# One program for setup and projection, x loaded ahead of the context, expert-weight bounds from sums of squares

## The chip, the cores and the metric

The kernel runs on one core of a Trainium2 chip. The metric is the device time of one launch in microseconds, as the median of several runs. The clock that is quoted is the one granted to TensorE in the records of the trace.

## The reference

A transformer block on a batch of 32 sequences of 128 tokens with 256 channels: cross attention with 16 heads of 16 channels, then a feed-forward layer with 8 experts, of which each token uses two.

```python
def _L0_xattn_ref(query, key, value, Wq, Wk, Wv, Wo):
    ...
    qb = proj_blocks(query, Wq)      # (x @ W.T), heads, blocks of 64 positions
    kb = proj_blocks(key, Wk)
    vb = proj_blocks(value, Wv)
    ...
    scores = jnp.einsum('bhpqd,bhpkd->bhpqk', qg, kg) * scale
    attn = jax.nn.softmax(scores, axis=-1)
    ob = jnp.einsum('bhpqk,bhpkd->bhpqd', attn, vg)
    ...
    return out @ Wo.T

def _L0_ffn_ref(x, gate_w, w1, w2):
    probs = jax.nn.softmax(x @ gate_w, axis=-1)
    topw, topi = jax.lax.top_k(probs, TOP_K)
    topw = topw / topw.sum(axis=-1, keepdims=True)
    ...
    def body(acc, params):
        w1_i, w2_i, cw = params
        h = jax.nn.gelu(x @ w1_i, approximate=False)
        return (acc + cw[..., None] * (h @ w2_i), None)
    ...
x = x + _L0_xattn_ref(_layernorm(x, axis=-1), ctx_1024, ctx_1024, L0_xattn_Wq, L0_xattn_Wk, L0_xattn_Wv, L0_xattn_Wo)
x = x + _L0_ffn_ref(_layernorm(x, axis=-1), L0_ffn_gate_w, L0_ffn_w1, L0_ffn_w2)
```

## The kernel before, in words

Matrix products run in 16-bit floats. Each f32 operand is scaled by a power of two and split into a high and a low f16 part; a product is three matmuls (high-high, high-low, low-high). The scales come from the largest absolute value of each tensor, which must be known before the first split.

The program is a row of blocks (`with nc.Block()`); a block ends at a barrier over all engines. Inside one, each engine runs its own list of instructions in order and meets the others at semaphores. There is no scheduler: the order on an engine is the order of the code.

1. Setup. SyncE (SP) issues the transfers in this order: the four attention weights and the gate weight, the context in four quarters (`ctx_in`), x in four quarters (`x_in`). VectorE (DVE) takes the largest value of the weights (L247, L250) and of the context (four times L254, then L257), GpSimd (POOL) reduces over the partitions (L236), `pow2_scales` (L188 to L191) makes powers of two, ScalarE (ACT) and DVE split the attention weights (L295, L274).
2. Projection, eight groups of four sequences. `groups` calls `body` for group -1, then 0 to 7; in the body of group g an engine works on the projections of g, on the inputs of g+1 (`nx`), and DVE on the layer-norm statistics of g+2. ACT normalises x (L498, L502), POOL makes the low part (L476), TensorE (PE) transposes (L572, L580), ACT copies the transposed x (L524) and takes the high part of the context (L517), which DVE completes (L432). PE projects Q and K (L552, twelve matmuls each) and V (L588); ACT and DVE split the results (L510, L426, L536, L445); SP stores them (L374, L378). Beside that SP loads `w1` and `w2` of one expert a group (L357) and DVE takes their largest value (L394, twice a group): `largest`. At the end of the stage the scales of the experts are made (L456 to L464).
3. Attention, 64 units (`units`; eight heads of one sequence each). SP loads Q and K of the unit three ahead (`stacks`, L664, L667) and V of the sequence of the present unit (`values`, L674).
4. Second layer norm and routing logits, then the list building: DVE counts and ranks the experts, and builds a sorted token list in 32 steps (L1216, L1218), which PE sums (L1264). Meanwhile SP loads the first two experts by size (`load_rank`, L1149), and ACT takes the high part of the first (`weights_hi`, eight pieces, L1132). DVE takes its low part (L1137) at the start of the next block.
5. Experts: 71 tiles of 128 tokens (L1339 gathers, L1369, L1396, L1418); then the results are combined.

A detail of POOL: a `partition_all_reduce` stands behind a configuration instruction (an ISA row, MODIFY_POOL_CONFIG in the trace), and so does the first `tensor_tensor` that follows it.

## Time and profile before

| | us |
|---|---|
| median of 3 runs | 927.75 (926.48 to 928.71) |
| the profiled execution, its own time | 926.19 |
| its span | 924.5 |
| setup block | 0 to 27.7 |
| projection block | 27.7 to about 152 |
| attention block | about 152 to 360 |
| routing logits | 360 to 411 |
| list building | 411 to about 449 |
| experts and combination | about 449 to 924.5 |

The span runs from the first to the last instruction of the profiled execution. The clock row of the profile shows TensorE at full clock in most of setup, projection and attention, and at half of it from 361 to 474 us.

### The profile page before, as it was taken

The page shows a single profiled execution, that of the slowest core. Times are in us where ns is not written, and L with a number is a line of the kernel's source. Part 1 is how long each engine was busy: PE and PEld are TensorE (multiplying, and loading weights), DVE is VectorE, ACT ScalarE, POOL GpSimd, SP SyncE. Part 2 cuts the span into 40 slices and gives each one's busy share as a digit, 9 for nine tenths or more (in the row PEclk, how much of TensorE's full clock was granted, in tenths as well). Part 3 has the DMA queues.
Part 4 walks back from the last instruction along what each step waited for, and adds up shares of the span by engine and source line. Part 5 has one row for each costly group of instructions (what it writes and reads, how often), then busy time and mean ns, then how long its engine had stood idle before and what let it go on. Part 6 is the DMA issues. An engine that isn't in the chain of part 4 may idle for free. (4 is left out here: it accounts for less than half of the span.)

```text
span 924.5 us, 26895 instructions
## 1 busy us (share of the span) xinstructions
PE 712.6 (77%) x9768; PEld 620.3 (67%) x9769; DVE 635.3 (69%) x1645; ACT 460.5 (50%) x720; POOL 357.7 (39%) x324
## 2 busy tenths in 40 slices
PE   1287773999999994433399999999999999999920
PEld 1154442888888883331288989898989898989910
DVE  5479985799999996779656656565656565453547
ACT  0577751988888882642144444443444444333300
POOL 0122202788888884410223333332323333332200
PEclk9999995999999995555599999999999999999965
DMA  9768883434343430225477111111111111111059
GB/s 302 243 209 293 287 287 111 94 88 93 90 90 92 91 71 12 103 69 182 142 245 259 47 45 46 40 49 34 49 40 43 45 41 45 40 51 34 25 183 362
DMA packets 124576, 108.00 MB, mean 117 GB/s; under 512 B 57741, under 2 KB 112015, under 8 KB 124528
## 3 DMA queue, kind: packets, MB, share of 16 engines
q1 hardware_dynamic: 117712, 89.68, 31.1%
q0 software_dynamic: 6816, 17.71, 6.1%
q8 instruction: 26, 0.43, 0.2%
q14 instruction: 22, 0.18, 0.1%
HBM read 77.73 MB, written 30.54 MB: 117 GB/s over the span
## 5 line engine op out<-in xcount | busy, mean ns | idle before, releaser
L1462 ACT ACTIVATE phase_region<-bank,zero,s_pre 128x512 f32<-128x512 f32 x142 | 110.4, 778 | 225.0 <-PE bank L1396 225.0
L1396 PE MATMUL bank<-phase_region,expert_weights 128*128 128x128 f16 x3408 | 205.3, 220 | 2.1 <-ACT phase_region L1454 2.1
L1418 PE MATMUL bank<-expert_weights,phase_region 128*128 x1704 | 205.6, 279 | 0.2
L1396 PEld LDWEIGHTS bank<-phase_region,expert_weights 128*128 x3408 | 199.1, 98 | 4.5 <-issue 2.5
L1418 PEld LDWEIGHTS bank<-expert_weights,phase_region 128*128 128x128 f16 x1704 | 167.4, 100 | 23.3 <-issue 1.3
L1348 POOL DMA_INDIRECT expert_out<-beside_region,attn_weights x71 | 72.0, 1014 | 269.9 <-DVE beside_region L1473 258.4
L715 POOL TENSOR_TENSOR phase_region<-phase_region 128x1024 f16<-128x1024 f32 x64 | 136.4, 2132 | 27.7 <-ACT phase_region L834 19.2
L1487 DVE TENSOR_SCALAR phase_region<-phase_region,s_hid 128x512 f16<-128x512 f32 x142 | 69.0, 486 | 90.6 <-ACT phase_region L1462 90.2
L1489 DVE SCALAR_TENSOR_TENSOR phase_region<-phase_region,s_hid 128x512 f16<-128x512 f32 x142 | 106.7, 751 | 5.1
L1339 POOL DMA_INDIRECT beside_region<-x_split,attn_weights x71 | 70.8, 997 | 69.2 <-issue 66.5
L757 DVE TENSOR_REDUCE bank<-bank 128x8 f32<-128x512 f32 x128 | 85.0, 667 | 18.0 <-ACT beside_region L828 13.7
L815 ACT ACTIVATE phase_region<-bank,pbias,s_attn 128x512 f32<-128x512 f32 x128 | 91.1, 757 | 1.1 <-POOL phase_region L715 0.5
L1473 DVE COPY beside_region<-bank 128x256 f32<-128x256 f32 x71 | 30.2, 425 | 85.4 <-PE bank L1418 85.4
L871 PE MATMUL bank<-phase_region 128*128 128x128 f16 x512 | 66.2, 223 | 0.7 <-ACT beside_region L828 0.6
L834 ACT ACTIVATE phase_region<-phase_region 128x1024 f16<-128x1024 f32 x64 | 66.5, 1040 | 0.0
L872 PE MATMUL bank<-beside_region 128*128 128x128 f16 x512 | 65.7, 222 | 0.0
L1454 ACT ACTIVATE phase_region<-bank 128x512 f16<-128x512 f16 x71 | 41.8, 588 | 39.7 <-PE bank L1369 39.7
L552 PE MATMUL bank<-phase_region,attn_weights 128*128 128x512 f16 x192 | 45.4, 388 | 12.5 <-DVE beside_region L445 10.5
L1132 ACT ACTIVATE expert_weights<-expert_weights,to_fp_scale (+1 forms) x64 | 45.1, 717 | 14.8 <-DMA expert_weights<-in_L_ffn_w_dram 14.8
L871 PEld LDWEIGHTS bank<-phase_region 128*128 128x128 f16 x512 | 49.5, 99 | 4.0 <-ACT beside_region L828 1.2
L884 PE MATMUL bank<-beside_region,phase_region 128*128 128x34 f16 x1536 | 48.8, 178 | 2.8 <-POOL phase_region L715 2.8
L1137 DVE SCALAR_TENSOR_TENSOR expert_weights<-expert_weights,to_fp_scale (+1 forms) x64 | 47.2, 748 | 5.5 <-ACT expert_weights L1132 4.5
(181 smaller groups left out, 1030.1 us busy)
## 6 DMA issues: line engine op xcount, KB each, us to landing
expert_weights<-in_L_ffn_w_dram SPq DMA_DIRECT2D x32, 1024.0 KB, 6.2
qk_split<-beside_region SPq DMA_DIRECT2D x64, 128.0 KB
phase_region<-qk_split SPq DMA_DIRECT2D x64, 128.0 KB, 2.4
expert_weights<-expert_out SPq DMA_DIRECT2D x8, 1024.0 KB, 13.3
v_split<-beside_region SPq DMA_DIRECT2D x8, 544.0 KB, 4.5
beside_region<-v_split SPq DMA_DIRECT2D x64, 68.0 KB, 2.3
expert_weights<-in_ctx_dram SPq DMA_DIRECT2D x4, 1024.0 KB, 10.5
residual<-in_x_dram SPq DMA_DIRECT2D x4, 1024.0 KB, 11.9
```

The lines of the kernel that those rows point to most:

```text
L715: nc.gpsimd.tensor_tensor(ph[:, pr.h, 1], prob[pr.h], ph[:, pr.h, 0], ALU.subtract)\
L757: nc.vector.tensor_reduce(mxu[:, n * HH:(n + 1) * HH], psb[S0 + n][:, :].rearrange("p (g k) -> p g k", k=BLK), AX.X, ALU.max)\
L815: nc.scalar.activation(prob[h][:, n * 512:(n + 1) * 512], psb[ST0 + n][:, :], ACT.Exp, bias=pbias[:, :], scale=s_attn[:, :]).then_inc(exp_ ...
L834: nc.scalar.activation(ph[:, pr.h, 0], prob[pr.h], ACT.Copy).then_inc(p_hi, 1)
L871: nc.tensor.matmul(o, QK[un.r][:, 1, hd, :], QK[un.r][:, 0, hd, :], start=True, stop=False)
L1339: nc.gpsimd.indirect_dma_start(out=xg[t % XG], out_offset=None, in_=xs[:, :], in_offset=bass.IndirectOffsetOnAxis(ap=list_token[:, t:t + 1 ...
L1348: nc.gpsimd.indirect_dma_start(out=ys[:, :], out_offset=bass.IndirectOffsetOnAxis(ap=list_row[:, t:t + 1].bitcast(U32), axis=0), in_=ysb[t ...
L1396: last = nc.tensor.matmul(psb[tile.par * NQ + q][:, (f % SQ) * SLOTS:(f % SQ + 1) * SLOTS], w1_tile(e, a, c, f), xT[:, tile.par, 2 * s + c ...
L1418: last = nc.tensor.matmul(psb[4 + tile.par][:, 0:E], hid[:, tile.par, s, f, :], w2_tile(e, a, f), start=(n == 0), stop=(n == len(OUTPUT_TE ...
L1462: nc.scalar.activation(gel[:, q], psb[tile.par * NQ + q][:, :], ACT.Gelu, bias=zero1[:, :], scale=s_pre[:, :]).then_inc(gel_done, 1)
L1487: nc.vector.tensor_scalar(hi, gel[:, q], s_hid[:, :], None, ALU.mult).then_inc(h_hi, 1)
L1489: nc.vector.scalar_tensor_tensor(lo, gel[:, q], s_hid[:, :], hi, ALU.mult, ALU.subtract)\
```

## The change

Setup and projection become one block. x's first quarter is loaded ahead of the context, the other three behind it. The weight scales (columns 0 to 4) are made on their own, and the context's scale in column 5 later, by a second `partition_all_reduce` that POOL runs between the splits of group 0 and group 1. ACT copies x ahead of the context for group 0. The expert weights leave the projection stage: SP loads all 16 matrices in the attention stage, one every fourth unit, in the order `stacks`, `weight`, `values`. In the list building ACT squares each matrix in place and sums it along the row (`accum_out`); the power of two made from the largest sum's root replaces the one made from the largest value. DVE makes the scales after the last list step, and ACT's eight `weights_hi` wait for them. `load_rank(0)` waits for two squares, `load_rank(1)` for all sixteen. `combine_coef` is now made behind the scales.

```diff
-        CTX, WQ, WK, WV, WO, WG, W1, W2 = 4, 0, 1, 2, 3, 5, 6, 7
+        CTX, WQ, WK, WV, WO, WG, W1, W2 = 5, 0, 1, 2, 3, 4, 6, 7
...
             @block.sync
             def _(sp):
-                def weight(w, m, gr):
-                    sp.dma_start(
-                        WSF[:, bass.ds((m * NX + gr.g) * CH + PIECE, CH)].rearrange("p (c n) -> p c n", n=w.shape[2]),
-                        w[bass.ds(gr.g, 1)].rearrange("a (c p) n -> p (a c) n", p=P)).then_inc(w_ld[gr.par], 16)
+                for n, w in enumerate((wq, wk, wv, wo)):
+                    sp.dma_start(wst[:, n], w.rearrange("(c p) n -> p c n", p=P)).then_inc(weights_in, 16)
+                sp.dma_start(gst, gate_w.rearrange("(c p) n -> p c n", p=P)).then_inc(gate_in, 16)
+                load_x(0)
+                for q in range(4):
+                    sp.dma_start(ctx_all[:, q * QB * E:(q + 1) * QB * E].rearrange("p (b e) -> p b e", e=E),
+                                 ctxt[q * QB:(q + 1) * QB].rearrange("b s e -> s b e")).then_inc(ctx_in[q], 16)
+                for q in range(1, 4):
+                    load_x(q)
...
                 def body(gr):
-                    if nx.exists():
-                        if gr.o >= 1:
-                            sp.wait_ge(amx_done, g * 2)
-                        weight(w1, 0, nx)
-                        sp.wait_ge(c_T, nx.g + 1)
-                        weight(w2, 1, nx)
...
             @block.vector
                     if gr.exists():
-                        largest(gr, 0)
...
-                    if gr.exists():
-                        largest(gr, 1)
...
                 statistics(Group(0, 0))
+                dve.wait_ge(w_gmax, 1)
+                link = pow2_scales(dve, 0, 5, wchain, None)
+                dve.sem_inc(w_scaled, 1)
...
                 factors(Group(0, 0))
+                ctx_largest(0)
...
+                for q in range(1, 4):
+                    ctx_largest(q)
+                dve.wait_ge(cmax_done, 4)
+                nc.vector.tensor_reduce(absmax[:, CTX:CTX + 1], cmax, AX.X, ALU.max).then_inc(ctx_absmax, 1)
+                dve.wait_ge(ctx_gmax, 1)
+                link = pow2_scales(dve, CTX, CTX + 1, cchain, None)
+                dve.sem_inc(ctx_scaled, 1)
...
             @block.gpsimd
+                pool.wait_ge(w_absmax, 2)
+                nc.gpsimd.partition_all_reduce(gmax[:, 0:5], absmax[:, 0:5], P, bass.bass_isa.ReduceOp.max)\
+                    .then_inc(w_gmax, 1)
...
                         nc.gpsimd.tensor_tensor(xhs[:, 1], xh, xhs[:, 0], ALU.subtract).then_inc(xh_split, 1)
+                    if gr.o == -1:
+                        pool.wait_ge(ctx_absmax, 1)
+                        nc.gpsimd.partition_all_reduce(gmax[:, CTX:CTX + 1], absmax[:, CTX:CTX + 1], P,
+                                                       bass.bass_isa.ReduceOp.max).then_inc(ctx_gmax, 1)
...
             @block.scalar
+                        parts = (ctx_hi, x_copy) if nx.o >= 1 else (x_copy, ctx_hi)
...
+                    if un.exists() and un.o % 4 == 0:
+                        weight(un)
...
-            if rank >= 1:
+            if rank == 0:
+                sp.wait_ge(squared, 2)
+            else:
+                sp.wait_ge(squared, 2 * NX)
                 sp.wait_ge(w_in, rank * 32)
...
+                dve.wait_ge(squared, 2 * NX)
+                nc.vector.tensor_reduce(absmax[:, W1:W2 + 1], norms.rearrange("p (m n) -> p m n", m=2), AX.X, ALU.max)\
+                    .then_inc(w_norm, 1)
+                dve.wait_ge(e_gmax, 1)
...
+                act.wait_ge(w_ld, 2 * NX * 16)
+                for e in range(NX - 1, -1, -1):
+                    for m in range(2):
+                        w = WSF[:, (2 * e + m) * CH:(2 * e + m + 1) * CH]
+                        nc.scalar.activation(w, w, ACT.Square, accum_out=norms[:, m * NX + e:m * NX + e + 1]).then_inc(squared, 1)
+                act.wait_ge(scaled, 1)
                 for k in range(CHUNKS):
                     weights_hi(act, 0, k)
```

On POOL, at the start of the program. Before: the setup block's reduction (L236), then, in the projection block, the copy of the context (L473) and the first two splits (L476).

```order
L236 ISA
L236 ISA gmax<-absmax 128x6 [waits A_absmax_done,A_consts_done]
L210 UNCONDITIONAL_BRANCH
L466 UNCONDITIONAL_BRANCH [waits barrier_Pool_Activation_PE_DVE_SP_gather]
L473 COPY phase_region<-expert_weights 128x1024
L476 ISA
L476 TENSOR_TENSOR phase_region<-phase_region 128x1024 [waits B_xh_hi]
L473 COPY phase_region<-expert_weights 128x1024 [waits B_c_T]
L476 TENSOR_TENSOR phase_region<-phase_region 128x1024 [waits B_xh_hi]
```

The same place after the change (L403 and L419 are the two reductions, L413 the copy, L416 the split).

```order
L403 ISA
L403 ISA gmax<-absmax 128x5 [waits A_w_absmax]
L413 COPY phase_region<-expert_weights 128x1024 [waits A_ctx_in0]
L416 ISA
L416 TENSOR_TENSOR phase_region<-phase_region 128x1024 [waits B_xh_hi]
L419 ISA
L419 ISA gmax<-absmax 128x1 [waits A_ctx_absmax]
L413 COPY phase_region<-expert_weights 128x1024 [waits B_c_T]
L416 ISA
L416 TENSOR_TENSOR phase_region<-phase_region 128x1024 [waits B_xh_hi]
```

Between the two splits there are now a reduction and two more configuration instructions; the second reduction is at the same time the one that the context's scale waits for.

On DVE, the end of a group's body in the loop of the projection stage. Before, with the second `largest` (L394) between the statistics (L409) and the factors (L414, L416), and the first one at the head of the next body:

```order
L409 BN_AGGR bn_mv<-bn_st 128x2 x3
L394 ISA [waits B_w_ld1]
L394 ISA
L394 TENSOR_REDUCE phase_region<-expert_weights 128x1
L414 RECIPROCAL rstd<-std 128x4 [waits B_sd_done]
L416 SCALAR_TENSOR_TENSOR neg_mean_rstd<-bn_mv,rstd 128x4 [waits B_rstd_done]
L445 SCALAR_TENSOR_TENSOR beside_region<-bank,beside_region 128x16x16 [waits B_v_hi]
```

After the change:

```order
L311 BN_AGGR bn_mv<-bn_st 128x2 x3
L316 RECIPROCAL rstd<-std 128x4 [waits B_sd_done]
L318 SCALAR_TENSOR_TENSOR neg_mean_rstd<-bn_mv,rstd 128x4 [waits B_rstd_done]
L344 SCALAR_TENSOR_TENSOR beside_region<-bank,beside_region 128x16x16 [waits B_v_hi]
L344 SCALAR_TENSOR_TENSOR beside_region<-bank,beside_region 128x16x16 x3
```

The factors now follow the statistics with nothing between them.

On ACT, the list building block. Before, the exponentials of the gate (L1241) and the first expert's high parts (L1132):

```order
L1241 ACT_TABLE_LOAD
L1241 ACTIVATE phase_region<-phase_region,zero,s_gate 128x32 [waits E_rchain]
L1132 ACTIVATE expert_weights<-expert_weights,to_fp_scale 128x512 [waits E_w_in]
L1132 ACTIVATE expert_weights<-expert_weights,to_fp_scale 128x512 x7
L1151 UNCONDITIONAL_BRANCH
```

After, with the sixteen squares (L1245) and a wait for the scales:

```order
L1240 ACT_TABLE_LOAD
L1240 ACTIVATE phase_region<-phase_region,zero,s_gate 128x32 [waits E_rchain]
L1245 ACTIVATE expert_weights,phase_region<-expert_weights 128x2048 [waits C_w_ld]
L1245 ACTIVATE expert_weights,phase_region<-expert_weights 128x2048 x15
L1113 ACTIVATE expert_weights<-expert_weights,to_fp_scale 128x512 [waits E_w_in,E_scaled]
L1113 ACTIVATE expert_weights<-expert_weights,to_fp_scale 128x512 x7
L1135 UNCONDITIONAL_BRANCH
```

The high parts moved behind the squares and behind a wait for DVE.

## Rows read from the trace of the kernel before

**Rows 1.** Busy time by stretch: PE, PEld, DVE, ACT, POOL, granted clock, DMA share, GB/s

```profile
0.00:27.70 27.70, 3.65 (x16) 3.29 (x17) 16.15 (x25) 3.71 (x5) 1.60 (x12) 1.00 0.98 309
27.70:152.00 124.30, 85.77 (x576) 53.75 (x576) 94.20 (x186) 78.52 (x145) 25.35 (x17) 0.96 0.72 246
152.00:360.00 208.00, 185.04 (x3392) 160.44 (x3392) 177.01 (x548) 163.98 (x257) 169.13 (x136) 0.94 0.37 83
```

**Rows 2.** Setup's reductions of the context (L254): min/median/max ns, first and last start

```profile
L254 DVE TENSOR_REDUCE phase_region<-expert_weights x4: 2285/2286/2286, 10.2 to 19.2; 128x1 f32<-128x2048 f32 x4
```

**Rows 3.** Timeline of the projection's start: start, length, engine, instruction, [idle before]

```profile
27.75 1.28 ACT L488 ACT_TABLE_LOAD   x1 [1.51 <-PEq L210]
...
37.57 2.11 POOL L476 TENSOR_TENSOR phase_region<-phase_region 128x1024 f16<-128x1024 f32 x1 [8.76 <-issue]
...
56.38 1.19 ACT L536 ACTIVATE beside_region<-bank 128x256 f16<-128x256 f32 x4
```

**Rows 4.** ACT's groups in 27.7 to 152: busy us, mean ns, idle before

```profile
L510 ACT ACTIVATE beside_region<-bank 128x512 f16<-128x512 f32 x32 | 17.2, 591 | 9.2 <-DMA qk_split<-beside_region 7.0 <-PE bank L552 2.1
L498 ACT ACTIVATE phase_region<-residual,neg_mean_rstd,rstd 128x256 f32<-128x256 f32 (+1 forms) x32 | 16.6, 588 | 8.2 <-DVE neg_mean_rstd L416 8.2
...
L502 ACT ACTIVATE phase_region<-phase_region 128x1024 f16<-128x1024 f32 x8 | 8.5, 1057 | 0.3
```

**Rows 5.** DVE's groups in the same stretch

```profile
L394 DVE TENSOR_REDUCE phase_region<-expert_weights 128x1 f32<-128x2048 f32 (+1 forms) x16 | 36.4, 2275 | 0.1
L426 DVE SCALAR_TENSOR_TENSOR beside_region<-bank,beside_region 128x512 f16<-128x512 f32 x32 | 20.4, 685 | 12.0 <-ACT beside_region L510 11.8
...
L432 DVE SCALAR_TENSOR_TENSOR phase_region<-bank,to_fp_scale,phase_region 128x512 f16<-128x512 f32 x16 | 11.2, 741 | 4.4 <-ACT phase_region L517 4.4
L404 DVE BATCH_NORM_STATS2 bn_st<-residual 128x6 f32<-128x256 f32 (+1 forms) x32 | 11.1, 409 | 0.0
```

**Rows 6.** POOL's configuration ahead of the projection's first split: ns, starts

```profile
L476 POOLq MODIFY_POOL_CONFIG  x2: 11/11/11, 28.8 to 28.9; - x2
```

**Rows 7.** The same ahead of the attention's first split

```profile
L715 POOLq MODIFY_POOL_CONFIG  x2: 11/11/11, 159.4 to 159.4; - x2
```

**Rows 8.** Timeline: the attention's first two splits on POOL

```profile
166.28 4.22 POOL L715 TENSOR_TENSOR phase_region<-phase_region 128x1024 f16<-128x1024 f32 x2 [6.92 <-issue]
```

**Rows 9.** Timeline of the projection from 119 us on

```profile
119.20 1.19 ACT L536 ACTIVATE beside_region<-bank 128x256 f16<-128x256 f32 x4
...
121.54 2.07 ACT L498 ACTIVATE phase_region<-residual,neg_mean_rstd,rstd 128x256 f32<-128x256 f32 x4 [1.15 <-DVE neg_mean_rstd L416]
...
131.30 1.21 ACT L536 ACTIVATE beside_region<-bank 128x256 f16<-128x256 f32 x4 [1.22 <-PE bank L588]
...
136.70 1.09 ACT L510 ACTIVATE beside_region<-bank 128x512 f16<-128x512 f32 x2 [4.19 <-DMA qk_split<-beside_region]
...
141.89 4.68 PE L588 MATMUL bank<-attn_weights,phase_region 128*128 128x256 f16 x24 [5.03 <-DVE beside_region L426]
...
146.61 1.22 ACT L536 ACTIVATE beside_region<-bank 128x256 f16<-128x256 f32 x4 [6.10 <-PE bank L588]
```

**Rows 10.** Timeline of the attention stage: V's loads, and TensorE's use of V

```profile
248.31 1.27 SPq L674 DMA_DIRECT2D beside_region<-v_split  x2
...
255.57 0.76 PE L884 MATMUL bank<-beside_region,phase_region 128*128 128x34 f16 x24
```

**Rows 11.** V's loads in the page's part on DMA issues: count, KB each, us to landing

```profile
beside_region<-v_split SPq DMA_DIRECT2D x64, 68.0 KB, 2.3
```

**Rows 12.** Timeline of the list building and of the next block's start

```profile
412.10 0.41 ACT L1241 ACTIVATE phase_region<-phase_region,zero,s_gate 128x32 f32<-128x32 f32 x1
...
427.32 5.01 ACT L1132 ACTIVATE expert_weights<-expert_weights,to_fp_scale 128x512 f16<-128x512 f32 x8 [14.81 <-DMA expert_weights<-in_L_ffn_w_dram]
...
444.68 0.74 DVE L1222 TENSOR_TENSOR phase_region<-phase_region 128x568 f32<-128x568 f32 x1
...
448.83 5.39 DVE L1137 SCALAR_TENSOR_TENSOR expert_weights<-expert_weights,to_fp_scale 128x512 f16<-128x512 f32 x8 [0.56 <-PEq L1151]
```

More of the change, by code:

```diff
@@ L512, in body @@
                     if nx.exists():
[L513 to L526 removed]
+                        parts = (ctx_hi, x_copy) if nx.o >= 1 else (x_copy, ctx_hi)
+                        for part in parts:
+                            part(gr, nx)
                     if gr.next(2).exists():
@@ L540, in body @@
                         last.then_inc(v_hi, 1)
+                act.wait_ge(eps_set, 1)
                 deviation(Group(0, 0))
+                act.wait_ge(w_scaled, 1)
+                for n in range(4):
+                    act.wait_ge(weights_T, n + 1)
+                    nc.scalar.activation(WT[:, 0, n].rearrange("p c n -> p (c n)"), psb[4 + n][:, :], ACT.Copy,
+                                         scale=sc[:, n:n + 1]).then_inc(weights_hi, 1)
                 groups(act, body)
@@ L546, in _ @@
             def _(pe):
+                pe.wait_ge(ident_done, 2)
+                pe.wait_ge(weights_in, 64)
+                for n in range(4):
+                    for oc in range(EC):
+                        for ic in range(EC):
+                            last = nc.tensor.transpose(psb[4 + n][:, ic * E + oc * P:ic * E + (oc + 1) * P],
+                                                       wst[:, n, oc, ic * P:(ic + 1) * P], identf[:, :])
+                    last.then_inc(weights_T, 1)
                 def project(bank0, w, src):
@@ L1107, in build @@
         iota8 = iot[:, 0:NX]
+        norms = carve(2 * NX, F32)
         HB = B // 2
```

237 lines of the change are left out of this document (103 added, 134 removed).

## The prediction

> **What bounds the kernel now.** I read the stages first [rows 1]. In setup the DMA engines are busy 0.98 of the time: weights, context and x stream in, and the engines wait for them. In the projection stage DVE is the busiest of the elementwise engines (94.2 of 124.3 us), TensorE has 85.8, the DMA share is 0.72. In attention TensorE, DVE, ACT and POOL all have between 164 and 185 of 208 us, so little there waits, and the DMA share is 0.37. The change touches the first two stretches, the attention's transfers and the list building; the experts' part, more than half the span, keeps its instructions.
>
> Then I followed who waits for whom. Setup: the four context reductions take 2.29 us each and start 3.0 us apart, from 10.2 to 19.2 us; that is the rate at which 1 MB quarters land [rows 2]. So the context, which comes first, holds everything until 22 us, and x until the next block at 27.75 [rows 3]. Projection: I take as the mark of a group its first V copy on ACT (L536). Group 0 has it at 56.38 [rows 3], group 5 at 119.20, group 6 at 131.30, group 7 at 146.61 [rows 9]. A full period is thus (119.20 - 56.38) / 5 = 12.56 us, and the last one 15.31. Inside a period ACT waits 1.15 us for DVE's factors [rows 9], which in DVE's queue stand behind a maximum over expert weights of 2.28 us [rows 5]. The last group has two more waits: 4.19 us for stores of Q to land, which queue behind 2 MB of expert weights, and a V product that takes 4.68 us after 5.03 us of idling [rows 9].
>
> **The start: the block boundary and the order of loads.** With x's quarter in the context's old place it is there at 10.2, the context's quarters at 13.2, 16.2, 19.2 and 22.2 [rows 2]. DVE's statistics take 4 x 0.41 [rows 5] and small steps, to 12.1. ACT's table load is 1.28 us [rows 3] and now stands behind the wait for those statistics, so the standard deviation is there at 13.7, the factors at 14.3. DVE then does one context reduction (to 16.6), the gate and four weight splits (3.3 us, estimated as four at 0.69, the mean of L426 [rows 5], and the gate's two), then the three other reductions, 6.9 us: 27.0 with the last small one. Were POOL free, its reduction and DVE's scale chain would end at about 28.3.
>
> POOL isn't free, and this is the step on which I choose. POOL's configuration instruction itself takes 11 ns, but the first split came long behind it: configured at 28.8, started at 37.57, 8.7 us [rows 3, 6]; configured at 159.4, started at 166.28, 6.9 us, where the row puts 6.92 us of idling down to no releaser [rows 7, 8]. In both cases the work before had been a partition reduction; splits that follow splits show no such gap. I read it as a switch between two sets of POOL routines that costs 6.9 to 8.7 us, paid from the instruction on. Before, the switch to the reduction was always made long ahead. After, the order is copy, switch, split, switch, reduction, copy, switch, split. The copy ends at 14.3 (13.2 plus 1.0). Switch one: 14.3 + 8.7 = 23.0, where the split's input is ready at about 19.3; I take 8.7, the row with a saturated DMA, since here the loads run until 31. Split 2.1: 25.1. Switch two, 8.7: 33.8. Reduction and three small DVE steps, 1.1: the context's scale at 34.9, against 28.3 with POOL free. Bounds: 6.9 both times gives 31.3; a hidden switch 28.3. Switch three, 35.3 to 42.2 or 44.0, hides behind the path below.
>
> The Trainium skill (GPSIMD Engine Reference, section 2.1 Instruction dispatch) says that the first call to a freshly loaded kernel pays an instruction-memory load of about 6 us without a visible instruction. The trace agrees in kind and shows more, 6.9 and 8.7. By the page's figure the scale would come at about 29.5 and the kernel at about 908.5.
>
> From the scale at 34.9 to the first V copy of group 0, in order: two high parts of the context on ACT 1.3 (taken as long as the pair of L426), two low parts on DVE 1.4, statistics of group 1 and the small steps behind them (aggregate, root, factors) 2.7, x normalised 2.1, its high part 1.0, high parts of Q and K 2.2, the last low parts 1.3, the next context's low parts 1.4, the next statistics and the root 2.2; sum 15.6 (means of [rows 4, 5], two of a kind overlapping by 0.1). That gives 50.5. Q's product, from 29 on, and K's, from 37.7 on, are done before ACT comes to them. Against 56.38 it is **5.8 us saved**; I take 5.5, as V's product after an idle stretch may run at half rate. Range 3.5 to 12.3 (scale at 28.3, other terms kept).
>
> **The loop.** Without the two maxima the factors are ready when ACT ends its V copies. ACT then gains the 1.15 us less handoff, and DVE, which now also takes V's low parts at once, frees K's banks earlier. Following one period link by link, from V copy to V copy: V copies 1.2, x normalised and its high part 3.1, Q's and K's high parts 2.3 (K's product ends at 5.45 and sets them), low parts of K 1.3, of the context 1.4, statistics 1.4, aggregation and root 0.7: 11.35 us before rounding. The DMA engines lose 2 MB a period, so store waits go too. Five periods save 5 x (12.56 - 11.35) = 6.0, the sixth, without statistics, 12.10 - 10.75 = 1.35: **7.4 us**. Bounds 5 and 8.
>
> **The tail.** Without weights ahead of them the stores land earlier: the last period loses its 4.19 us wait in part, since K's product (5.45 after the mark) sets the pace then. V's product starts at 7.95; at 2.4 GHz its 24 x 256 columns take 2.6 us and a little, at 1.2 the 4.68 of the row. So I expect 10.75 us at the full rate, 12.6 at half: against 15.31 it is 2.7 to 4.6, and I take **3.5**. The scale chain of the experts at the end ran beside the last store of V; its removal is worth nothing.
>
> **Attention.** Sixteen 1 MB transfers at one every fourth unit. At 3.0 us each [rows 2] V's loads, issued behind one, come 3 us later; they are issued from 248.31 on, in 1.3 us, and used at 255.57 [rows 10]; with 2.3 us to land [rows 11] that leaves 3.7 us. K and Q are loaded three units ahead. I cost it at 0, bounds 0 and 3. If that cover were gone each transfer would stall TensorE for what is over. The switch ahead of the first split is gone too, as POOL comes with the right routines: at most 1.2 us, I take 0.5 saved, as TensorE and ACT are near full there as well.
>
> **The list building.** ACT squares sixteen matrices from 412.5 on [rows 12]. A row for 2,048 elements doesn't exist. 1,024 take 1.06 [rows 4], 512 back to back 5.01 / 8 = 0.63 [rows 12]; so 512 more cost 0.43, and 2,048 cost 1.06 + 0.86 = 1.9: 16 x 1.9 = 30.4, end 442.9. Bounds: 1.75 (overlap) and 2.3 (the accumulator costs extra; twice 1.06 plus 0.2), 440.5 to 449.3. DVE's list steps end at 444.5, as two coefficient steps left their front. So DVE is last by 1.6 us and the squares hide; beyond 2.0 us each they don't. The Trainium skill (ScalarE: Activation LUTs, Rules for kernel authors) has 0.3 us and 0.83 ns an element for each activation, 2.0 us here. By it the squares end at 444.5, a tie with the list, and the sum stays.
>
> What isn't hidden: from 444.5 a reduction, POOL's (0.6 with both handoffs; its switch was made at the block's start), five chained DVE steps 1.05, scales at 446.3; then ACT's eight high parts, 5.0 [rows 12], 451.3. DVE's own way: four small steps and two coefficients, 1.1, then the 3.6 us that were there, 451. The next block's DVE work started at 448.83 [rows 12], 0.56 after the end of this one; now at 451.9. **3.0 us lost**, bounds 2.6 and 7. The second expert's load starts at 443 instead of 428 and lands at about 451, still ahead of the next block's third load.
>
> **The sum.** 5.5 + 7.4 + 3.5 + 0.5 - 3.0 = 13.9 us less. The profiled execution took 926.19 (span 924.5), which gives 912.3; the median of the runs is 1.6 above it, 927.75, which gives **914 us**.
>
> **The rivals.** (a) The switches of POOL cost little in the start: then the scale is there at 28.3 to 31.3 and 3.6 to 6.6 us more are saved: 907 to 910. For it: the 8.7 us case lay under the heaviest DMA traffic. Against: 6.9 was seen at light traffic too. The page of the Trainium skill named above would put the time here. (b) Less is gained: squares of 2.3 us (4.8 us more on the path), or a period that stays near 12 because another wait takes the maximum's place: 917 to 923. (c) Slower: the expert weights starve the attention's loads. If a 1 MB transfer delays V's or the scores' loads by d beyond the 3.7 us of slack, it costs 16 x d; from d = 0.87 us on the gain is gone. With d = 1.5 it is 914 + 24 = 938. For it: packets there are small (0.37 of DMA time for only 83 GB/s, [rows 1]) and would queue behind large ones. Against: 3.0 us is a whole transfer's time. (d) The change does nothing that matters: the start is paid back by switches and the list stage, 926 to 930.
>
> **How the numbers follow.** My forecast (911 to 917) has 0.46, (a) 0.22, (b) 0.19, (c) 0.09, (d) 0.04. Time 914; the range reaches into (a) and most of (b): 906.5 to 921. Differences under 0.2% can't be told from no change here. Faster 0.88, same 0.03, slower 0.09.
>
> **What would show it.** The mark of group 0 near 50.5 (56.4 less 5.8); POOL's second reduction starting at 32 to 34, with unexplained idling before it; periods of 11.3 to 11.4; a last one under 13; the block's end 16 us earlier; squares of 1.9 us; the high parts of the first expert starting right behind the scales, and 3 us more from the first list step to the next block. I'd be wrong if the reduction follows its input at once, if attention takes over 209 us, or if the squares pass 2.0 us.

## The result: 5 us of the 14 forecast

Ten runs of the changed kernel have a median of 923.13 us (919.40 to 929.82), the ten of the kernel before beside them 928.88; the ratio is 0.9947, 95% interval 0.9933 to 0.9962. So it is faster, by about 5 us, and the time is above the forecast range (906.5 to 921). The profiled execution took 923.27 us, its span is 921.6; before it was 926.19 and 924.5 [rows 1]. The two profiles differ by 2.9 us, the medians by 5.8: the profiled execution of the changed kernel lies at its median, that of the kernel before 2.7 us below its own. So the stages compared below add up to 2.9 us and not to 5.8.

### The profile page after: what moved, and what is told of

Its sections match the earlier page's. It is cut to its first block and busy times, and to the rows that moved or that the text cites. A ratio compares the mean times of both kernels' runs of the same rounds, so it can differ in the third digit from the quotient of the medians.

```text
span 921.6 us, 26904 instructions
## 1 busy us (share of the span) xinstructions
PE 714.5 (78%) x9768; PEld 621.6 (67%) x9769; DVE 602.9 (65%) x1635; ACT 489.1 (53%) x751; POOL 358.1 (39%) x325
## 5 line engine op out<-in xcount | busy, mean ns | idle before, releaser
L849 PE MATMUL bank<-phase_region 128*128 128x128 f16 x512 | 66.9, 225 | 0.4 <-ACT beside_region L806 0.4
L836 PE MATMUL bank<-phase_region 128*128 128x128 f16 x512 | 41.3, 226 | 17.3 <-DMA phase_region<-qk_split 16.9
L1380 PE MATMUL bank<-identh,beside_region 128*128 128x128 f16 x284 | 28.3, 223 | 31.4 <-issue 16.6
```

The lines of the kernel that those rows point to most:

```text
L849: nc.tensor.matmul(o, QK[un.r][:, 1, hd, :], QK[un.r][:, 0, hd, :], start=True, stop=False)
```

## The profile after

By stretch, as in [rows 1]: busy time of PE, PEld, DVE, ACT, POOL, then granted clock, DMA share, GB/s. There is no setup block any more. The second stretch ends about where the loop does, the third with the attention stage.

```profile
0.00:27.70 27.70, 5.25 (x24) 4.63 (x25) 13.14 (x32) 7.00 (x11) 3.16 (x14) 0.80 0.99 313
27.70:138.40 110.70, 85.48 (x568) 52.68 (x568) 62.80 (x159) 72.94 (x138) 23.93 (x16) 0.92 0.38 124
138.40:346.40 208.00, 180.69 (x3346) 158.41 (x3346) 174.11 (x538) 164.75 (x257) 167.99 (x134) 0.96 0.78 164
```

DVE lost a third of its work in the loop, and the DMA share moved from the loop to the attention stage, 0.37 to 0.78. Next the marks: ACT's first V copy of a group (L486 here, L536 before) for groups 0, 5, 6 and 7, and the last V product (compare [rows 3, 9]).

```profile
52.26 1.22 ACT L486 ACTIVATE beside_region<-bank 128x256 f16<-128x256 f32 x4 [0.69 <-PE bank L555]
...
109.15 1.19 ACT L486 ACTIVATE beside_region<-bank 128x256 f16<-128x256 f32 x4
...
120.02 1.21 ACT L486 ACTIVATE beside_region<-bank 128x256 f16<-128x256 f32 x4 [1.23 <-PE bank L555]
...
128.08 4.16 PE L555 MATMUL bank<-attn_weights,phase_region 128*128 128x256 f16 x24 [2.50 <-DVE beside_region L327]
...
132.28 1.21 ACT L486 ACTIVATE beside_region<-bank 128x256 f16<-128x256 f32 x4 [5.57 <-PE bank L555]
```

The period is (109.15 - 52.26) / 5 = 11.38 us, the last one 12.26. By group 7 the kernel is 14.3 us ahead (146.61 before). The splits of the attention stage on POOL, first and last start, in the page of before and of after:

```profile
L715 POOL TENSOR_TENSOR phase_region<-phase_region x64: 2121/2132/2142, 166.3 to 348.8; 128x1024 f16<-128x1024 f32 x64
```

```profile
L693 POOL TENSOR_TENSOR phase_region<-phase_region x64: 2122/2132/2140, 150.9 to 344.2; 128x1024 f16<-128x1024 f32 x64
```

From the first to the last split it took 182.5 us, and it takes 193.3: of a lead of 15.4 us, 4.6 are left. From here on "the attention stretch", or "the stretch", is this distance. The next rows are TensorE's waits in the stage: us in total, times, longest. The wait of 11.3 us is that for the stage's first load, which took 11.2 before.

```profile
PE bank L836 <- DMA phase_region<-qk_split: 16.9, 9, 11.3
...
PEld bank L836 <- issue: 6.3, 10, 1.3
PEld bank L862 <- DMA beside_region<-v_split: 4.7, 6, 1.9
PE bank L862 <- DMA beside_region<-v_split: 3.5, 4, 1.7
```

Without that first one TensorE waits 5.6 us for the scores' operands (Q and K) and 3.5 for V, 9.1 us in all; the kernel before has no such wait. V's loads landed in 2.3 us [rows 11]. The next rows are those loads now, and then the weights (times from issue to landing):

```profile
L642 SPq DMA_DIRECT2D beside_region<-v_split x64: 533/548/1983, 146.0 to 337.2; - x64
...
DMA to landing us min/median/max: 2.2/4.9/6.6
```

```profile
L650 SPq DMA_DIRECT2D expert_weights<-in_L_ffn_w_dram x16: 404/405/492, 145.5 to 331.7; - x16
...
DMA to landing us min/median/max: 5.5/6.3/7.2
```

Last, the list building and the next block's first DVE work (compare [rows 12]):

```profile
406.71 0.41 ACT L1240 ACTIVATE phase_region<-phase_region,zero,s_gate 128x32 f32<-128x32 f32 x1
407.03 1.90 ACT L1245 ACTIVATE expert_weights<-expert_weights 128x2048 f32<-128x2048 f32 x1
408.83 0.19 ACT L1245 ACTIVATION_READ_ACCUMULATOR expert_weights<-expert_weights 128x1 f32 x1
408.93 1.89 ACT L1245 ACTIVATE expert_weights<-expert_weights 128x2048 f32<-128x2048 f32 x1
...
440.89 5.01 ACT L1113 ACTIVATE expert_weights<-expert_weights,to_fp_scale 128x512 f16<-128x512 f32 x8 [3.49 <-DVEq L1213]
...
446.22 5.39 DVE L1118 SCALAR_TENSOR_TENSOR expert_weights<-expert_weights,to_fp_scale 128x512 f16<-128x512 f32 x8 [0.87 <-PEq L1135]
```

From the Exp (L1240) to the next block's DVE work it takes 39.5 us, 36.7 before.

## Experiments: the start

The expectations name their explanations by letters. A: the small loads of the attention stage wait behind a whole megabyte, as they stand in the same queue (A1) or share the engines (A2). B: the bytes slow everything in proportion. C: GpSimd finds the routines that the launch before left. D: each launch starts with nothing loaded. E: VectorE and ScalarE set the start themselves. S: SP's own time for issuing sets the stage.

**pool_set.** One tiny operation, in the last block:

```
+            @block.gpsimd
+            def _(pool):
+                nc.gpsimd.tensor_tensor(gmax[:, 0:2], gmax[:, 2:4], gmax[:, 4:6], ALU.subtract)
```

> The changed kernel with one tiny elementwise tensor_tensor on GpSimd in the last block, which leaves its elementwise routines loaded when the launch ends. Theory C (the set that the last launch left is the set that the next one finds; the changed kernel ends on the partition reduction, the kernel before on elementwise work): the first affine_select is back at 1.7 us from 9.9, the first partition reduction comes at 9.5 to 11 in place of 18.3, the first group's mark moves from 52.3 to about 50.5, and the time falls by 1.5 to 2.5 us. Rival D (each launch starts with nothing loaded and the kernel before hid it otherwise): affine_select stays at 9.9 and the time at 923.

Measured: 916.34 us, ratio to the kernel before 0.9884 (0.9862 to 0.9907). POOL's timeline, of the changed kernel and then of this one:

```profile
9.92 0.28 POOL L400 TENSOR_SCALAR_AFFINE_SELECT identf<-identf 128x128 f32<-128x128 f32 x1 [8.70 <-issue]
...
18.34 0.39 POOL L403 PARTITION_ALL_REDUCE gmax<-absmax  x1 [7.88 <-issue]
...
27.08 2.11 POOL L416 TENSOR_TENSOR phase_region<-phase_region 128x1024 f16<-128x1024 f32 x1 [7.36 <-issue]
35.02 0.38 POOL L419 PARTITION_ALL_REDUCE gmax<-absmax  x1 [5.82 <-issue]
```

```profile
1.72 0.29 POOL L400 TENSOR_SCALAR_AFFINE_SELECT identf<-identf 128x128 f32<-128x128 f32 x1 [0.49 <-POOL identh L397]
...
9.55 0.40 POOL L403 PARTITION_ALL_REDUCE gmax<-absmax  x1 [7.29 <-DVE absmax L359]
...
22.22 2.11 POOL L416 TENSOR_TENSOR phase_region<-phase_region 128x1024 f16<-128x1024 f32 x1 [7.37 <-issue]
...
30.59 0.38 POOL L419 PARTITION_ALL_REDUCE gmax<-absmax  x1 [6.26 <-issue]
```

The first elementwise operation of a launch waits 8.7 us or nothing, by what the launch before did last. Group 0's mark is at 48.01 instead of 52.26: 4.3 us, more than theory C's 1.5 to 2.5, and the second reduction shows the same lead, 35.02 - 30.59 = 4.4. TensorE's clock isn't the reason, though it was granted 0.52 from 16 to 36 us in the changed kernel's profile and 1.00 up to 41 us in this one: from the second reduction to ACT's first high part of Q it is 9.5 us in both.

The edit accounts for these 4.3 us alone. The profiles differ by 7.0 us in span, and the rest is in stages whose code is the same: the last period is 10.89 us for 12.26, as V's product ran at the full rate, the attention stretch 189.6 for 193.3, while the routing took 0.8 us more and the experts 1.6.

**before_left** does the opposite to the kernel before: it puts a partition reduction in the last block.

```
+                nc.gpsimd.partition_all_reduce(gmax[:, 0:2], absmax[:, 2:4], P, bass.bass_isa.ReduceOp.max)
```

> The kernel before, with one partition reduction on GpSimd in its last block, whose result nobody reads: it leaves the launch with the reduction's routines loaded, as the changed kernel does. Theory C (the loaded set outlives the launch): the first affine_select moves from 1.7 to 9.9 us; the reduction at 21.9 us, which waits for the context's maximum, follows at its old time, as the two switches of 8 us end at 18 us; so the time stays within 2 us of the kernel before. If the order of a program's own operations set the start, affine_select stays at 1.7.

Measured: 929.14 us, ratio 1.0009 (0.9996 to 1.0022), and

```profile
9.35 0.28 POOL L230 TENSOR_SCALAR_AFFINE_SELECT identf<-identf 128x128 f32<-128x128 f32 x1 [8.18 <-issue]
```

against 1.69 in the kernel before. So in two kernels the last GpSimd operation of one launch decides whether the first of the next waits; that routines stay loaded is the reading of it. Here it costs nothing: the reduction still waits for the context's maximum, 13.38 us long, and starts at 23.34. That is later than the 21.93 of the kernel before because the context's maxima are, 11.6 to 20.6 for 10.2 to 19.2. This profile's span is 927.3 us and the other's 924.5, and all of the 2.8 us lie ahead of the attention stage (first split at 169.1 and 166.3).

**fewer_switches.** pool_set, and the first group's low part of x moved from POOL to DVE, behind all context maxima:

```
                 dve.wait_ge(cmax_done, 4)
                 nc.vector.tensor_reduce(absmax[:, CTX:CTX + 1], cmax, ...)
+                dve.wait_ge(xh_hi, 1)
+                nc.vector.tensor_tensor(xhs[:, 1], xh, xhs[:, 0], ALU.subtract).then_inc(xh_split, 1)
```

> As the run before it in this list, and the first group's low part of normalised x is computed on VectorE, so that GpSimd does not change its routines between the weights' reduction and the context's. If the switches set the start (theory C, and the chain of the prediction through them): the context's reduction follows its maximum at about 22 to 26 us in place of 35.0, the first group's mark moves from 52.3 to 42 to 46, and the time falls by 6 to 10 us. Rival E (VectorE's and ScalarE's own work at the start is what ends late, and the switches lie beside it): the mark moves by less than 3 us, the time by under 3.

Measured: 916.43 us, ratio 0.9862 (0.9837 to 0.9886), the same as pool_set. The context's reduction starts at 27.2 instead of 30.6, but ACT's first high part of Q at 40.4 instead of 40.1. Rival E's bound on the mark holds (48.11). The low part now starts at 27.0, though its source was there at 19.9: what the switches gave, DVE's queue took.

**early_split.** The same, with the low part ahead of the last two maxima.

> As the run with fewer switches, but the first group's low part on VectorE stands ahead of the last two context maxima instead of behind them. In the run before, it waited until 27.0 us though its source was ready at 19.9. If that order alone ate the gain of the missing switches, TensorE's transposes of x start at 21 to 22 us instead of 28.3, the context scale is ready at 29 to 30 us, and the first group's first q part moves from 40.1 to 37 to 38 us: the time is 2 to 3 us below the run with the elementwise operation alone (916.3), 913 to 914.5. If VectorE's maxima of the context bound the start, the scale moves by the split's own 1.2 us and nothing is gained beyond 1 us.

Measured: 919.77 us, ratio 0.9891 (0.9872 to 0.9909). The first Q part is at 37.9, as expected, and the mark at 45.59, 2.4 us ahead of pool_set. But the first split of the attention stage is at 144.6 (145.2 in pool_set): the last period took 12.56 us here, with V's product at the half rate, and 10.89 there. And the attention stretch took 193.2 us, at the upper end of the changed kernel's own code, so the total missed its 913 to 914.5.

## Experiments: the attention stretch

**moved.** No weight transfer in the attention stage: experts 1 to 5 in the projection loop, 7, 6 and 0 at the routing stage's start.

```
-                    if un.exists() and un.o % 4 == 0:
-                        weight(un)
+                    if gr.o < 2:
+                        for m in range(2):
+                            load_weight(sp, gr.o + 2, m)
+                    elif gr.o < 4:
+                        load_weight(sp, gr.i + 4, gr.o - 2)
...
+                for e in (7, 6, 0):
+                    for m in range(2):
+                        load_weight(sp, e, m)
                 groups(sp, body)
```

The first piece leaves the attention's SP, the second is in the projection's, the third in the routing's.

> The changed kernel with no weight transfer in the attention stage: the matrices of experts 1 to 5 are issued in the projection loop (two per group up to group 1, then one), those of 7, 6 and 0 at the start of the stage that makes the routing logits. Theory A and rival B both: the attention stage goes back to 182.5 us between its first and last probability split. What it tells apart is where the loop's gain came from: if it was the sixteen maxima on VectorE, the loop keeps its period of 11.4 us with the bytes in it, and the time is 913 to 915; if it was the bytes, the period goes back towards 12.6 in the groups that load, and the time is 918 to 921.

Measured: 922.83 us, ratio 0.9944 (0.9925 to 0.9964). The splits on POOL:

```profile
L694 POOL TENSOR_TENSOR phase_region<-phase_region x64: 2116/2132/2140, 150.8 to 333.7; 128x1024 f16<-128x1024 f32 x64
```

The stretch is 182.9 us, so the transfers are the loss but for 0.4 us. The loop's periods stay at 11.38 with up to 2 MB in them, but for one of 12.7: the maxima on DVE were what the loop had to lose, not the bytes. And the gain was lost again: from the last split to the Exp it took 71.3 us instead of 62.5. ACT's wait for a store in that stage names it:

```profile
ACT phase_region L1003 <- DMA x_split<-phase_region: 9.8, 1, 9.8
```

**late_weights.** pool_set, experts 1 to 5 in the loop as in moved, the six transfers of experts 7, 6 and 0 behind the routing stage's last store, and the squares in an order that takes these late.

> The kernel with the tiny elementwise operation at the end, and no weight transfer in the attention stage: experts 1 to 5 in the projection loop as in the earlier run, 7, 6 and 0 behind the last store of the routing stage, with a semaphore each, and the squares taken in the order 5, 4, 7, 3, 2, 1, 6, 0. If the nine microseconds that the earlier run lost in the routing stage were its stores queued behind six megabytes, the stretch from the last probability split to the Exp is back at 63 us from 71.3, the attention stage stays at 183 us, and the time is 907 to 910, if the six late megabytes land within the squares of the others (19 us). If they don't, ScalarE waits at expert 6 or 0, and the list building ends 3 to 8 us later: 911 to 916.

Measured: 912.5 us, ratio 0.9819 (0.9796 to 0.9842). The stretch is 182.9 us and the list building 39.5, so the late megabytes came in time. The routing stage takes 66.6, not 63: SP's six issues took 9.6 us and hold the block's end.

**quarters**, **act_queue** and **act_quarters** cross the transfers' size with the engine that issues them. Quarters (256 KB, one in each unit; `w1`'s rows of 4 KB become rows of 2 KB, `w2`'s stay at 1 KB):

```
-                        w[bass.ds(expert, 1)].rearrange("a (c p) n -> p (a c) n", p=P)).then_inc(w_ld, 16)
+                        part = w[bass.ds(expert, 1), q // 2 * P:(q // 2 + 1) * P, q % 2 * 512:(q % 2 + 1) * 512]
...
-                    if un.exists() and un.o % 4 == 0:
+                    if un.exists():
                         weight(un)
```

> The changed kernel with each 1 MB weight transfer of the attention stage cut into four of 256 KB, one in each unit instead of one in every fourth: same bytes, same rows or half rows, 64 issues on SP in place of 16. Theory A (small loads of scores and values queue behind a whole 1 MB transfer, which lands in 6.3 us, while they are needed within two units): the queue in front of a load shrinks to a quarter, TensorE's waits for qk_split and v_split inside the stage (15 us summed over the waits in the changed kernel) nearly vanish, first to last probability split on GpSimd takes 183 to 185 us in place of 193.3, and the program about 914 to 916. Rival B (16 MB more through the same engines and SBUF slow everything in proportion): the stretch stays at 192 to 194 us and the time at 923.

> The kernel with the tiny elementwise operation at the end, and the same sixteen whole transfers in the attention stage, at the same units, but issued by ScalarE on its own queue instead of by SP. Theory A1 (the small loads wait because they stand behind the 1 MB transfer in the same queue): values land in 2.3 to 3 us in the median instead of 4.8, TensorE's waits for v_split (7.7 us) go, the stretch is 183 to 186 us from 189.6. Theory A2 (they wait because the sixteen engines are shared whichever queue asks): landing stays at 4 us and more, and the stretch at 188 to 193 us. ScalarE's sixteen issues of 0.4 us lie in its idle time either way.

act_queue and act_quarters are built on pool_set, quarters on the changed kernel itself, so that between them the stretches compare and the times don't. The `weight(un)` of the two stands at the end of ScalarE's body of a unit, with `act.dma_start`.

> The kernel with the tiny elementwise operation at the end and the quarters of 256 KB, one in each unit, issued by ScalarE. With SP issuing them, its issues stood back to back (some 6.4 us for two units where the stage needs 5.7), though the small loads landed in 2.2 to 2.7 us again. If SP's issue time was what was left of the loss in that run (theory S), the stage takes 183 to 187 us here, if ScalarE's 64 issues of 0.4 us find idle time. If they don't (ScalarE was busy 21.7 of 25 us, and 64 issues add 3.2), the stage is at 190 to 200 us. If the landing times alone decide (theory A2), it is 183 to 185 us in both runs, which the run with SP has spoken against already.

Measured (the changed kernel's code ran in four profiles: after, pool_set and the two with a changed start):

| | SP issues | ScalarE issues |
|---|---|---|
| 16 x 1 MB | stretch 193.3, 189.6, 191.8, 193.2 | 193.5; 920.03 us, ratio 0.9890 (0.9868 to 0.9911) |
| 64 x 256 KB | 190.7; 921.57 us, ratio 0.9927 (0.9903 to 0.9951) | 184.3; 911.60 us, ratio 0.9812 (0.9791 to 0.9833) |

The splits on POOL in quarters, and in act_quarters:

```profile
L699 POOL TENSOR_TENSOR phase_region<-phase_region x64: 2118/2132/2142, 152.1 to 342.8; 128x1024 f16<-128x1024 f32 x64
```

```profile
L683 POOL TENSOR_TENSOR phase_region<-phase_region x64: 2124/2131/2142, 147.7 to 332.0; 128x1024 f16<-128x1024 f32 x64
```

Neither step alone helps clearly, both together bring back nearly all (185.1 again in best, below). Rival B is worth at most the 1.8 to 2.6 us that are left then, as all 16 MB are still there. Changing the queue alone doesn't help: A1 falls, V's median landing is 4.1 us in act_queue. The Trainium skill (DMA: Bandwidth & Descriptors, section Issuing engines are not separate DMA queues) says that DMAs of all issuers run on the same 16 engines and interleave, and that a second issuer saves only sequencer time; act_queue agrees with the first part, act_quarters with the second. For with quarters on SP the loads land early (V 2.7 us in the median), but SP itself is late. Its timeline in quarters:

```profile
240.32 0.81 SPq L632 DMA_DIRECT2D phase_region<-qk_split  x2
241.23 0.37 SPq L635 DMA_DIRECT2D phase_region<-qk_split  x1
241.81 0.41 SPq L658 DMA_DIRECT2D expert_weights<-in_L_ffn_w_dram  x1
242.51 1.28 SPq L642 DMA_DIRECT2D beside_region<-v_split  x2
244.05 0.87 SPq L632 DMA_DIRECT2D phase_region<-qk_split  x2
245.01 0.37 SPq L635 DMA_DIRECT2D phase_region<-qk_split  x1
245.61 0.41 SPq L658 DMA_DIRECT2D expert_weights<-in_L_ffn_w_dram  x1
246.70 0.83 SPq L632 DMA_DIRECT2D phase_region<-qk_split  x2
```

Two units take 246.70 - 240.32 = 6.4 us here, on average 2 x 190.7 / 63 = 6.1, where an undisturbed pair takes 2 x 182.9 / 63 = 5.8. And SP hardly ever waits for its turn. Its waits for TensorE's scores from 180 to 330 us, in quarters and then in the changed kernel:

```profile
SPq L632 <- PE bank L856: 1.6, 3, 0.7
```

```profile
SPq L632 <- PE bank L850: 25.0, 33, 2.4
```

With ScalarE as the issuer these waits are back, at 23.3 us. So that is what was left of the loss in quarters. ScalarE's 64 issues of 0.39 us fitted between its own work.

**values_first.** pool_set, with V's loads ahead of the weight transfer:

```
-                    if un.exists() and un.o % 4 == 0:
-                        weight(un)
                     if un.h == 0 and un.exists():
...
                         values(un)
+                    if un.exists() and un.o % 4 == 0:
+                        weight(un)
```

> The kernel with the tiny elementwise operation at the end, and in the attention stage the values of a unit issued ahead of the weight transfer instead of behind it. Theory A1 or A2: values land in 2.3 us again and TensorE's waits for v_split (7.7 us in ten) vanish; the next unit's scores queue instead and are used two units later, so that half of the loss comes back: the stretch is 185 to 188 us from 189.6, the time 912 to 915. If the wait only moves to qk_split, stretch and time stay.

Measured: 930.38 us, ratio 1.0011 (0.9986 to 1.0036). The expectation was wrong by its sign: the stretch took 203.4 us, and the twelve executions lie between 926.83 and 939.49. V's wait did vanish, and the scores' took its place, and more:

```profile
PE bank L836 <- DMA phase_region<-qk_split: 28.7, 15, 11.6
PEld bank L836 <- issue: 15.2, 12, 1.7
```

The operands of the scores are the loads with the least room, and the next unit's are now issued right behind the megabyte. In the kernel before, K's load and its use, three units on:

```profile
245.07 0.37 SPq L667 DMA_DIRECT2D phase_region<-qk_split  x1
...
250.86 0.62 PE L858 MATMUL bank<-phase_region 128*128 128x128 f16 x8
```

That is 5.4 us from the end of the issue to the use, in every second unit, where V has 6.0 [rows 10].

**only_w1**, **only_w2** and **clear_attention** share a frame: early_split's start, pool_set's last operation, and the matrices that leave the attention stage go behind the stores of groups 1 to 5 and to the first issues of the list building. A matrix that stays is loaded in each eighth unit.

```
+                    if 1 <= gr.o <= 3:
+                        for m in (1,):
+                            load_weight(sp, g, m, w_ld)
...
+                    if un.exists() and un.o % TU == 0:
+                        load_weight(sp, un.i + un.o // TU, 0, w_ld)
```

This is only_w1, in the projection's SP and in the attention's. only_w2 has the two numbers of the matrix changed round; clear_attention has both matrices in the first piece and not the second.

> The start of the run with the early split, the tiny elementwise operation at the end, and no weight transfer in the attention stage: both matrices of expert g behind the stores of group g for groups 1 to 5, those of 7, 6 and 0 as the first issues of the list block; squares in the order 5, 4, 3, 7, 2, 1, 6, 0. If the sixteen transfers are all that slows the attention stage, it takes 183 us; the loop keeps its 11.37 us; the routing stretch is back at 63 us from 66.6, because SP's 9.6 us of issues no longer stand before the block's end. Sum: 919.8 of the early-split run less 10 is 908 to 911. If the transfers in the list block land too late for the squares, the list block is longer than 39.5 us and the time 911 to 915.

> As the run before it in this list, but the eight w1 matrices (rows of 4 KB) stay in the attention stage, one in each eighth unit, and only w2 goes elsewhere. If what costs is the number of megabytes beside the small loads, the loss is half of the 10 us: the stage takes 187 to 189 us. If the long rows are what holds an engine while a small load waits (cutting them to 2 KB rows took the DMA share from 0.85 to 0.66), nearly all of the loss is here: 190 to 193 us.

> The counterpart: the eight w2 matrices (rows of 1 KB) stay in the attention stage, w1 goes elsewhere. By megabytes: 187 to 189 us as well. By long rows: little is lost, 183 to 185 us. If it is the number of packets, 1 KB rows are the worse half: 190 us and more here, 185 with w1 alone.

| kernel | in the attention stage | stretch | first split | time | ratio |
|---|---|---|---|---|---|
| clear_attention | nothing | 182.5 | 153.6 | 917.77 | 0.9872 (0.9848 to 0.9897) |
| only_w1 | 8 MB, rows of 4 KB | 184.3 | 144.1 | 909.64 | 0.9799 (0.9775 to 0.9823) |
| only_w2 | 8 MB, rows of 1 KB | 190.0 | 144.2 | 914.11 | 0.9838 (0.9815 to 0.9861) |

Against 182.5, a w2 costs 7.5 / 8 = 0.9 us and a w1 1.8 / 8 = 0.2, each whole and issued by SP: it goes neither by megabytes nor by the long rows, and a whole megabyte as such is not the cause. The number of packets fits (1 MB is 1,024 rows of 1 KB and 256 of 4 KB), but nothing here separates it from the other things in which the two matrices differ. clear_attention lost 9 us in the loop, where two matrices a group are too many: ACT waited 7.9 us for stores of Q and K to land. With one a group it lost nothing.

**best.** pool_set, early_split and act_quarters in one.

> The changed kernel with the tiny elementwise operation at the end, the first group's low part on VectorE ahead of the last two context maxima, and the quarters of 256 KB issued by ScalarE in the attention stage. The three gains add if they sit in different stages: first q part at 37.9 us (from 40.1), the attention stage at 184 to 185 us, the list block at 39.5: 911.6 less 2 to 3 is 908.5 to 910. If the attention stage with all its bytes varies as it did in the runs with whole transfers (189.6 to 193.5), it can be 911.

Measured: 910.02 us, ratio to the kernel before 0.9803 (0.9782 to 0.9824). The first Q part is at 37.8, the stretch takes 185.1 us, the list building 39.5: the gains add. It beats both kernels and is level with only_w1.

## Why the prediction missed

| step | forecast | profile, after against before |
|---|---|---|
| start, to group 0's mark | 5.5 saved | 56.38 - 52.26 = 4.1 saved |
| loop, six periods | 7.4 saved | 7.2 saved |
| last period | 3.5 saved | 15.31 - 12.26 = 3.1 saved |
| attention, ahead of the first split | 0.5 saved | 1.1 saved |
| attention, sixteen transfers | 0 (0 to 3) | 10.8 lost |
| routing | - | 0.8 saved |
| list building | 3.0 lost | 2.8 lost |
| experts and end | 0 | 0.3 saved |

**The step that failed** is the attention's, costed at 0 with bounds 0 and 3. Moved shows that it is the loss, 193.3 against 182.9. In mechanism it was rival (c), which had a chance of 0.09, at 10.8 / 16 = 0.67 us a transfer. Four things in the step were wrong.

First, it let V's loads come 3 us later, the distance between two landings in setup, so that none would use up the slack of 3.7. They came 2.6 us later in the median and up to 4.3 (6.6 against 2.3). From issue to landing a megabyte takes 6.3 us here. That isn't the attention stage's doing: beside the stores of the projection stage it took 6.2 in the kernel before, whose trace could have told:

```profile
L357 SPq DMA_DIRECT2D expert_weights<-in_L_ffn_w_dram x16: 381/386/576, 27.7 to 126.6; - x16
...
DMA to landing us min/median/max: 5.8/6.2/8.0
```

Second, only V was followed. "K and Q are loaded three units ahead" was taken for safety, while their use follows the end of their issue by 5.4 us in every second unit, less than V's 6.0; of TensorE's 9.1 us of waits 5.6 are theirs. Third, SP's own time for issuing was not counted, which quarters shows to matter as soon as the transfers are small and many. Fourth, all sixteen transfers were taken as alike, where only_w1 and only_w2 show 0.2 us for one of `w1` and 0.9 for one of `w2`.

**The start.** The order of switches was right, one was missed. The first reduction was given no time of its own, as if POOL were free for it. In pool_set it starts at 9.55; in the changed kernel it came at 18.34, as two switches stood ahead of it, the first because of what the last launch left. The other switches were smaller than the 8.7 chosen (7.4, 5.8), so that the context's reduction started at 35.02, not far from the 33.8 forecast. In pool_set, where the missed switch is gone, the gaps of 7.37 and 6.26 in place of twice 8.7 bring the mark to 48.01, better than the 50.5 forecast. The two errors were of opposite sign, so that the start came within 1.4 us of its forecast is in part luck.

**The loop** held (11.38 against 11.35), and moved confirms its cause. **The last period** had two cases, 10.75 us with V's product at the full rate and 12.6 at half, and the runs show both. The next rows are that product in the changed kernel and in pool_set:

```profile
128.08 4.16 PE L555 MATMUL bank<-attn_weights,phase_region 128*128 128x256 f16 x24 [2.50 <-DVE beside_region L327]
```

```profile
123.83 2.79 PE L555 MATMUL bank<-attn_weights,phase_region 128*128 128x256 f16 x24 [2.50 <-DVE beside_region L327]
```

The periods are 12.26 and 10.89, behind the same wait of 2.50 us; what decides between them stays open. **The squares** held: 1.89 us each against 1.9, ending at 437.3 with DVE's list steps the later ones; and the list building lost 2.8 where 3.0 was written.

The table adds up to the 2.9 us of the two profiles. The other 2.9 between them and the medians (5.8) are not in it: the kernel before was profiled in an execution 2.7 us below its median. The profile of before_left, whose code is the same up to the last block, is 2.8 us longer, all of it ahead of the attention stage; against its mark of 58.51 the start would read 6.2 us saved instead of 4.1.

## What to carry to other kernels

Idle DMA engines are not free to a stage whose own loads are small and just in time: read when each of those loads is issued and used, how long a large transfer takes from issue to landing, and how full the issuing queue is. Two ways out worked here: to cut the transfers and give them to another issuer, both; or to leave in the stage only the matrices that disturb little and to load the others elsewhere. When a program's last library operation on GpSimd changes, look at the next launch's first one. A gain that moves work must be followed to the stage that it moves to: moved lost 8.8 us in the routing and clear_attention 9 in the loop.

## What was not expected of the hardware

- What GpSimd did last in one launch shows in the next: it idles 8.2 to 8.9 us ahead of the first elementwise operation, in two different kernels and their variants, or 0.5. Behind the other switches in the starts shown, GpSimd idled 5.8 to 7.9 us, and 8.8 in the kernel before [rows 3]. The Trainium skill (GPSIMD Engine Reference, section 2.1 Instruction dispatch) has about 6 us for the first call after a load; the traces put most of them above that.
- ScalarE's read of the accumulator is an instruction of its own, 0.19 us, and half hidden: squares of 1.89 us follow each other every 1.90, while two of the high parts (L1113, 0.72 us each, without accumulator) take 1.32 together. So it costs about 0.1 us each.
- The attention stretch varies by 3.7 us between profiles once 16 MB run beside it (189.6 to 193.3), and by 0.4 without (182.5 to 182.9 in five profiles: the kernel before, before_left, moved, late_weights, clear_attention).
- In the changed kernel the granted clock is 0.93 from 151 to 201 us, where the kernel before has 0.99 to 1.00 from 166 us on. From 167 us, behind two waits for loads of 1.7 and 1.0 us, TensorE's matmuls of 128 columns took 0.31 to 0.32 us each, and 0.22 to 0.23 again from 171.4 us on. What that added isn't separated. Over the whole attention stretch the granted clock is 0.98, against 1.00 in the kernel before, and fewer_switches, at 0.99, took 191.8 us; the waits for loads, 9.1 us, are most of the 10.8 by themselves.
